# A clearing on GpSimd waits for the last scaling of probabilities, and the last stage's weights are quantised in middle batches

## The edit

GpSimd's clearing of `hq[:, 2, :]` waits for `p_full` of the last unit (signalled by the last scaling of each half) instead of `s_full` (signalled by the last scores). The five steps of `quantise_weights` move from behind the units (6, 1), (6, 2), (6, 3), (7, 0), (7, 1) to behind the units (2, 3), (3, 3), (4, 3), (5, 3), (6, 3), step 0 first. The instructions are the same.

```diff
@@ gpsimd
             for par in range(2):
-                pool.wait_ge(s_full[par], C_UNITS[-1] + 1)
+                pool.wait_ge(p_full[par], C_UNITS[-1] + 1)
             nc.gpsimd.memset(hq[:, 2, :], 0.0).then_inc(sem("D_zero"), 1)
@@ vector
-                if b == B - 2 and i >= 1:
-                    quantise_weights(i - 1)
-                if b == B - 1 and i < 2:
-                    quantise_weights(i + 3)
+                if i == C_STEPS - 1 and B - 6 <= b < B - 1:
+                    quantise_weights(b - (B - 6))
```

## The program it belongs to

```python
# second cross attention (x is normalised first, context as it is)
q, k, v = x @ Wq, context @ Wk, context @ Wv          # 8 heads of 64
attn = softmax(einsum('bihd,bjhd->bhij', q, k) * 64 ** -0.5)
x = x + einsum('bhij,bjhd->bihd', attn, v).reshape(B, Nq, 512) @ Wo + bo

# last stage
def weight_fake_quant(w):                             # one scale for each row
    scale = max(abs(w), axis=1) / 127
    return clip(round(w / scale), -128, 127) * scale
xq = act_fake_quant(layernorm(x), clip_x)             # one scale for all of x
h = act_fake_quant(silu(xq @ w_gate.T) * (xq @ w_up.T), clip_down)
x = x + h @ weight_fake_quant(w_down).T               # gate and up weights likewise
```

## Baseline

| what | us |
|---|---|
| median of 3 runs | 713.22 (712.99 to 713.23) |
| the profiled execution | 711.25 |
| its span, first to last instruction | 709.4 |
| TensorE busy with matmuls | 618.0 (87%) |
| VectorE busy | 572.3 (81%) |
| ScalarE busy | 488.6 (69%) |
| GpSimd busy | 383.0 (54%) |

### Profiler output for the unedited kernel

How to read it: one execution, slowest core, us unless ns; L and a number is a source line. 1 busy time by engine, 2 the same in 40 slices (tenths; PEclk the granted TensorE clock), 3 DMA queues, 4 the chain that set the end, 5 groups by cost and what they waited for, 6 DMA issues and landing times.

```text
span 709.4 us, 15973 instructions
## 1 busy us (share of the span) xinstructions
PE 618.0 (87%) x5514; PEld 432.4 (61%) x5547; DVE 572.3 (81%) x1457; ACT 488.6 (69%) x1423; POOL 383.0 (54%) x419
## 2 busy tenths in 40 slices
PE   3699997889999989998999998998899999996533
PEld 2465654556666666655666666766677777765212
DVE  4667778999999886879999997646777777785586
ACT  2677776778888873478888887335777777773333
POOL 4968767999999911859999992111122121202300
PEclk9999999999999999999999999999999999996575
DMA  7510000111111120011111110000000000000002
GB/s 229 148 32 1 1 5 9 23 25 23 24 24 24 23 62 16 8 46 35 24 24 24 25 24 17 1 2 0 2 2 1 1 2 1 2 1 1 0 0 60
DMA packets 20219, 17.28 MB, mean 24 GB/s; under 512 B 7234, under 2 KB 15884, under 8 KB 20044
## 3 DMA queue, kind: packets, MB, share of 16 engines
q1 hardware_dynamic: 19308, 16.25, 9.0%
q10 hardware_dynamic: 832, 0.00, 0.1%
HBM read 8.91 MB, written 1.05 MB: 14 GB/s over the span
## 4 chain that ended last, share of the span: by engine, by line
PE 65%; DVE 18%; ACT 9%; issue 7%; DMA 0%; POOL 0%; POOLq 0%; DVEq 0%; SPq 0%; ACTq 0%
PE PS L818 9%; PE PS L1008 5%; PE PS L1033 4%; PE PS L870 4%; PE PS L989 4%; PE PS L845 3%; PE PS L1018 3%; PE PS L892 3%; PE PS L910 3%; PE PS L911 3%; DVE rsin L1617 3%; PE PS L827 3%; PE PS L823 2%; ACT pc L1240 2%; PE PS L772 2%
## 5 line engine op out<-in xcount | busy, mean ns | idle before, releaser
L1240 ACT ACTIVATE pc<-PS,nb,rsq 128x128 f32<-128x128 f32 x256 | 113.9, 463 | 0.9 <-DVE nb L1631 0.3
L818 PE MATMUL PS<-wqkv,hB 128*128 128x512 f32 x192 | 103.2, 621 | 4.4 <-DVE rsin L1617 2.4
L1313 ACT ACTIVATE pc<-PS,nb 128x256 f32<-128x256 f32 x128 | 58.9, 472 | 43.7 <-DVE nb L1815 43.7
L507 POOL TENSOR_TENSOR rsk<-btmp,neghalf 128x8 f32<-128x8 f32 x32 | 61.0, 1908 | 5.9 <-POOL btmp L502 5.9
L1815 DVE TENSOR_REDUCE nb<-PS 128x2 f32<-128x512 f32 x64 | 41.1, 685 | 25.8 <-PE PS L1008 25.8
L827 PEld LDWEIGHTS PS<-ident,rot 128*128 128x128 f32 x256 | 31.1, 141 | 43.7 <-issue 17.2
L507 POOL TENSOR_TENSOR rsq<-btmp,neghalf 128x8 f32<-128x8 f32 x32 | 53.6, 1674 | 5.9 <-POOL btmp L502 5.9
L1640 DVE TENSOR_TENSOR pc<-pc,rden 128x512 f32<-128x512 f32 x64 | 53.4, 835 | 2.2
L1240 ACT ACTIVATION_READ_ACCUMULATOR pc<-PS,nb,rsq 128x1 f32 x256 | 53.8, 210 | 0.0
L1613 DVE TENSOR_TENSOR rot<-PS,xeff 128x512 f32<-128x512 f32 x64 | 44.0, 688 | 6.8 <-ACT sq L1228 6.3
L1826 DVE TENSOR_SCALAR pc<-pc,rden 128x256 f32<-128x256 f32 x128 | 47.5, 413 | 2.3
(11 more groups left out here) (237 smaller groups left out, 1713.5 us busy)
## 6 DMA issues: line engine op xcount, KB each, us to landing
V<-V SPq DMA_DIRECT2D x48, 128.0 KB, 2.2
wqkv<-in_L_ffn_wqkv SPq DMA_DIRECT2D x2, 768.0 KB, 5.4
out<-x SPq DMA_DIRECT2D x4, 256.0 KB, 2.3
x<-in_x SPq DMA_DIRECT2D x1, 768.0 KB, 6.8
ctxT<-in_ctxT SPq DMA_DIRECT2D x1, 768.0 KB, 7.2
w<-in_L_ffn_w SPq DMA_DIRECT2D x2, 341.0 KB
ctxs<-in_ctx SPq DMA_DIRECT2D x1, 576.0 KB, 8.3
gel<-in_bands SPq DMA_DIRECT2D x1, 512.0 KB, 8.4
```

Of the source, the lines that this page charges most:

```text
L507: return tt(dst, tmp, neghalf[:, 0, 0:tmp.shape[1]], ALU.pow)
L818: i = mm(ps, hB[:, b % 2, j * P:(j + 1) * P], wqkv[:, w * INNER:(w + 1) * INNER], start=True, stop=True)
L1240: i = af(pc[:, g % 2, par, c * P:(c + 1) * P], c_bank(g, par)[:, c * P:(c + 1) * P], ACT.Exp, bias=nb[:, g % 2, at], scale=rsq[:, g % 8, 2 ...
L1313: i = af(pc[:, u % 2, par, n * S:(n + 1) * S], c_bank(u, par)[:, n * S:(n + 1) * S], ACT.Exp, bias=nb[:, u % 2, par * 2 + n:par * 2 + n + ...
```

## Expected

TensorE bounds the middle batches; in the last it runs dry and its clock falls. Gains 2.6 + 4.4 + 0.6 = 7.6 us take the profiled 711.25 to 703.6; plus the 2.0 us offset, 705.6 us, range 704.6 to 710.8.

## Timing with the edit

The edit saved 1.1% of the run time.

| | before | after |
|---|---|---|
| median, us (4 runs each) | 713.11 (711.16 to 713.23) | 704.72 (703.3 to 706.26) |
| profiled execution, us | 711.25 | 703.32 |
| its span, us | 709.4 | 701.5 |
| residual of the last batch starts at, us | 657.12 | 650.14 |

The ratio is 0.9889 (0.9856 to 0.9922): 1.1% faster, where 705.6 us was forecast. Within the profiles the span is 7.9 us shorter; the sum had said 7.6.

What follows compares the result with a forecast made beforehand.

Steps and rivals of the forecast that it cites:

- last maximum earlier: Last batch, VectorE: the last unit's maximum starts when its scores end, at 639.77 instead of 642.38, gaining 2.6 us.
- clock: values (7,2): Last batch, TensorE: values of unit (7,2) take 1.09 instead of 1.98 us at 2.4 GHz, saving 0.89 us.
- clock: turning to values (7,3): Last batch, TensorE: the stretch from turning to values (7,3) takes 1.83 instead of 2.70 us, saving 0.87 us.
- clock: values (7,3): Last batch, TensorE: values of unit (7,3) take 1.09 instead of 1.97 us, saving 0.88 us.
- clock: output projection: Last batch, TensorE: output projection L974 takes 1.95 instead of 3.75 us, saving 1.80 us.
- The collision: Last batch: GpSimd's clearing of hq holds VectorE's scaling of (7,2), 2.78 instead of 0.62 us; ending the delay gains 2.6 us.
- Rival (d): Last batch: moving the weights' steps makes the clearing's new wait empty; included in the forecast, no time of its own.
- The clock: End of the last batch: TensorE stays at 2.4 GHz until the stage's end, saving 4.4 us, bounds 0 to 4.4.
- rival (a): Last batch: TensorE's clock falls anyway in or behind the 1.7 us gap; 708.9 to 710.6 us, chance 0.34.
- The last stage: Behind the residual: VectorE's wait for the turned weights goes, 0.6 us; clock changes there 0, bounds +-0.9 us.
- The middle batches: Batches 2 to 6: each moved weights' step hides in 1.80 us of VectorE's waiting, costing 0 us.
- The 2.0 us between profile and median: Whole kernel: runs' median 713.22 lies 2.0 us above the profiled 711.25; carried over unexplained, 703.6 to 705.6 us.

## Review

### Why the prediction came out right

By its steps, all from the two profiled executions; the one after lies 0.08 us earlier at the start of a middle batch's maximum (595.20 against 595.28).

| step | predicted | measured |
|---|---|---|
| last maximum earlier | 2.6 | 642.38 - 639.69 = 2.69, less 0.08: 2.6 |
| values of (7,2) start | 643.48 | 643.41 |
| clock: values (7,2) | 0.89 | 1.98 - 1.10 = 0.88 |
| clock: turning to values (7,3) | 0.87 | 2.70 - (646.32 - 644.44) = 0.82 |
| clock: values (7,3) | 0.88 | 1.97 - 1.09 = 0.88 |
| clock: output projection | 1.80 | 3.75 - 2.02 = 1.73 |
| residual starts | 650.1 | 650.14 |
| residual to the end | 0.6 | (709.4 - 657.12) - (701.5 - 650.14) = 0.92 |

In the row from the turning to the values of (7,3) the prediction's parts (half of 1.04, 0.1, 1.09 and 0.1 us) add up to 1.81 us and not to its 1.83; measured are 1.88.

**The collision** was read rightly, and its two halves as well: moving the weights alone gives all, the new wait alone 1.74 us of the 2.6. Rival (d) is as the forecast had it: in the full change the new wait brings nothing. In the Trainium skill ("SBUF — State Buffer", section "Who interferes with whom") an engine holds the shared port pair for a whole instruction, whoever comes first. By that rule the runs agree: the pair of scalings takes 2.78 us where the clearing is in the way, 1.05 where only the 0.61 us of `y` is, 0.62 where neither is. One such collision is left in the changed kernel, off the path: its pair at 637.73 takes 1.02 us beside the 0.61 us of `zx`, and the next maximum still waits for TensorE. The prediction read the section's mention of copies as speaking against the new place; the section has it only under a condition on the operands, which the prediction left out. The copy from PSUM took 0.42 us inside the clearing.

**The clock** was the uncertain term (4.4), and it is its own: with the collision left in and only the wait filled, the same groups ran at full speed. It also stayed up in the new kernel's profile, 4.3 us. The wait before the values of (7,2), 1.68 or 1.69 us long, was passed without a fall in all six unfilled profiles of the changed kernel and its variants that have it. The argument for it was weaker than the outcome, though. I compared the lengths of two waits, and length alone doesn't decide: the clock fell behind 1.74 us in one profile and stayed up behind 2.97 us in another. What was wrong is rival (a)'s price. I let the clock stay down to the residual once it had fallen, as in the earlier trace rows, and gave 708.9 to 710.6. In the three profiles where it fell in the last batch without the clearing in the way, it came back behind two groups of slow matmuls (3.66, 3.73 and 3.79 us long together), and the fall in the changed kernel cost 0.7 us. That one came one wait earlier than (a) had it, before the scores of (7,3), and had under a quarter of (a)'s price of 3.3 to 5.0 us. In (a)'s own place the clock fell, apart from the kernel before, only behind waits of 2.53 and 2.54 us, in the two kernels with the weights in their old places, where the slow groups cost 1.6 and 1.5 us. Why the clock stayed down to the residual in the kernel before, where the wait was 2.92 us, and not in these is open.

**The last stage** was mis-sized by 0.3 us. The wait for the turned weights went as said (the copy of `wguT` starts 1.63 us behind the residual, 2.31 before: 0.68), and another 0.21 came from the first pass over the partitions, whose L1112 takes 0.38 us instead of 0.59: the clock is still up when it runs.

**The middle batches** cost nothing, and the stretched steps show that the reason was the right one.

**The 2.0 us between profile and median** I carried over unexplained; it came out at 1.4 (704.72 against 703.32). The 0.9 us between 705.6 and 704.72 are 0.3 us of the last stage and 0.6 of this offset. The prediction had no cause for the offset, so that it came out near is luck. In one of the later rounds the kernel before had no such offset (median 711.19, profile 711.25). The runs without a profile can't be looked into. Two of the 29 runs of the kernel before in another round took 704.98 and 705.37 us at a mean clock of 0.965 (the others at most 0.961), as little as the changed kernel. So the kernel before may not pay for the clock in every execution; which fall these two lack isn't known. What speaks for the early fall of the clock as its source: with start and last batch filled four runs lay within 0.8 us. That is few runs, and it stays open.

### What to carry to other kernels

When TensorE runs dry near the end of a stage, price the wait twice: once for its length, and once for the matmuls behind it at the lower clock; here the second was the larger (4.3 against 2.6 us). The second is a chance and has two prices: where the clock came back, 0.7 to 1.6 us. An instruction that writes SBUF on GpSimd can hold a VectorE one for its whole length (here a `tensor_scalar` in SBUF, 2.78 us instead of 0.62; the reductions and the copy from PSUM were not held), so look at what stands in front of VectorE in that stretch: moving other work out of its way can be worth all that delaying the GpSimd instruction is. And work that is moved "into slack" is safe up to the waiting that the trace shows at that very place, not up to an engine's idle share.

### What the runs showed of the chip that I had not expected

- The clock comes back inside a stretch of TensorE work: after a wait of 2.53 or 2.54 us the next groups ran at half speed (1.90 and 1.90 us, 1.97 and 1.75), the ones behind them at full speed.
- The same wait of 1.74 us, with the same work before it, was followed by scores of 1.13 or 1.14 us in nine profiles and of 1.90 us in one. At the same place a wait of 2.97 us left the clock at 1.00, and before the first turning of stage A it stayed up behind 2.87 and 3.32 us in two profiles and fell behind 2.85 us in another. Whether the clock falls is thus not settled by the wait's length alone.
- Matmuls whose result nobody reads, put where TensorE would wait, made the kernel faster (701.14 against 703.85 us), by the profiles all of it in the last stage. With fills at the start the clock was up at 31 us and fell at 150 us in both profiles; two kernels without fills had it up at both places. So each fill has to be judged by the whole time.
